# A transformer kernel on one core: routing steps reordered, expert rings of six, the shared expert spread over the expert pairs, and 64-key products widened to 128 columns in the second attention layer

## What was changed

The first attention's VectorE list has the routing's normalisation at the head of a step and the taking of the logits ahead of the normalisation of the attention; the first search for slots runs one step earlier. The ring of gathered rows goes from 4 to 6 and gathers run five pairs ahead; the ring of expert weights goes from 8 to 6. The shared expert's steps are put between the expert pairs (products at pair 2, 8, 14, 20, output two pairs on). GpSimd doesn't drain at the end of the expert phase. In the second attention the two 64-key products (passes 2 and 3), which wrote partitions 0 to 63 and 64 to 127, both write all 128, with 64 zero key columns on one side, and add up; the sum of exponents is split in two, with one half between those passes. The key tile grows to 320 columns, the exponents of the 64 keys move into the space of a weight that is loaded a phase later.

```diff
 KEYS1 = 3 * HALF
+KEYS_WIDE = 5 * HALF
 NEG = -3.0e38
...
                     "probs_masked": 2 if self.causal else 0, "weighted": 1, "attended": 1, "output_ready": 1,
-                    "residual_added": 1, "stats_ready": 1}
+                    "residual_added": 1, "stats_ready": 1, "half_shifted": int(self.shared_kv)}
         if what in by_batch:
...
                     ge(pe, L.sem("maxed"), L.at("maxed", len(L.units) * b + i))
-                t = pe.matmul(m.pS[:, e, KEYS1 * j:KEYS1 * j + KEYS1], q, m.keys1[at, p % 2, 2 * jp + j, b % 2, :],
+                t = pe.matmul(m.pS[:, e, KEYS1 * j:KEYS1 * j + KEYS1], q, m.keys1[at, p % 2, 2 * jp + j, b % 2, 0:KEYS1],
                               start=j == 0, stop=j == 1)
...
         if j == 0:
+            if i == 3:
+                ge(pe, L.sem("half_shifted"), L.at("half_shifted", b + 1))
             ge(pe, L.sem("exp_done"), L.at("exp_done", L.exps * b + min(i, 2)))
         for e, at, out, k in places(b, i, j):
-            pe.matmul(out, k, m.qT[at, p % 2, b % 2, :], start=j == 0, stop=False)
+            pe.matmul(out, k, m.qT[at, p % 2, b % 2, :], start=j == 0 and i < 3, stop=False)
...
             else:
-                side = slice(HALF * (i - 2), HALF * (i - 1))
-                yield e, at, m.pE[side, e, cols], m.keys1[at, p % 2, j, b % 2, T:KEYS1]
+                from_ = T + HALF * (i - 2)
+                yield e, at, m.pE[:, e, cols], m.keys1[at, p % 2, j, b % 2, from_:from_ + T]
         ge(pe, L.sem("maxT_ready"), L.at("maxT_ready", b + 1))
+        spread = m.spread_b if i < 2 else m.spread_halves
         for j in range(4):
-            for e, at, out, k in places(b, i, j):
-                t = pe.matmul(out, m.spread_b[at, j, 0:k.shape[1]], m.maxT[at, b % 2, :], start=False, stop=j == 3)
-        if i != 2:
-            t.then_inc(L.sem("shifted_ready"), 1)
+            for e, at, out, _ in places(b, i, j):
+                t = pe.matmul(out, spread[at, j, :], m.maxT[at, b % 2, :], start=False, stop=j == 3 and i != 2)
+        t.then_inc(L.sem("half_shifted" if i == 2 else "shifted_ready"), 1)
...
-    def weighted(b, sums=range(2)):
+    def weighted(b, sums=range(2), keys=range(2 if L.shared_kv else 1)):
         if 0 in sums:
...
             cols = slice(D * ones, D * ones + T)
-            for c in range(2 if L.shared_kv else 1):
+            for c in keys:
                 for j in range(4):
...
                                       stop=j == 3 and c == (1 if L.shared_kv else 0))
-        if 1 in sums:
+        if 1 in sums and keys[-1] == L.shared_kv:
             t.then_inc(L.sem("weighted"), 1)
...
             passes(k, 2, k + 1, 2)
+            L.of_batch(k - 1, weighted, (1,), (0,))
             passes(k, 3, k + 1, 3)
-            L.of_batch(k - 1, weighted, (1,))
+            L.of_batch(k - 1, weighted, (1,), (1,))
         else:
...
             if L.shared_kv:
-                t = act.activation(m.keys1[:, p % 2, j, :, :].rearrange("r b k -> r (b k)"), m.bank_p[:, 0:2 * KEYS1],
-                                   ACT.Copy, scale=own)
+                k = m.bank_p[:, 0:2 * KEYS1].rearrange("r (b k) -> r b k", b=2)
+                act.activation(m.keys1[:, p % 2, j, :, 0:KEYS1], k, ACT.Copy, scale=own)
+                t = act.activation(m.keys1[T // 2:T, p % 2, j, :, KEYS1 + HALF:KEYS_WIDE], k[T // 2:T, :, T:KEYS1],
+                                   ACT.Copy, scale=own[T // 2:T, :])
             elif L.rope:
...
+    if L.shared_kv:
+        act.activation(m.keys1[:, :, :, :, KEYS1:KEYS1 + HALF].rearrange("r p j b k -> r (p j b) k"),
+                       m.zeros[:, 0:HALF].unsqueeze(1).to_broadcast([T, 16, HALF]), ACT.Copy)
     for k in range(-5, B + (5 if L.routed else 2)):
...
     for k in range(-8, B + (4 if L.routed else 2)):
+        if L.routed:
+            within(k - 3, route_norm, (k - 3) % 2, dve, m, s)
         L.of_batch(k + 1, first_pass, 0)
             within(k + 5, combine_stats, dve, m, s)
-        if L.routed:
-            within(k - 3, route_norm, (k - 3) % 2, dve, m, s)
         if L.rope:
...
         L.of_batch(k + 1, max_pieces)
+        if L.routed:
+            within(k - 3, route_take_logits, dve, m, s)
         if L.rope:
...
             L.of_batch(k + 5, norm)
-            within(k - 3, route_take_logits, dve, m, s)
             within(k - 4, route_weights, (k - 4) % 2, dve, m, s)
             within(k - 3, route_pick, (k - 3) % 2, dve, m, s)
-            if B - 2 <= k < B + 2:
-                first_slots(dve, m, s, range(2 * (k - B + 2), 2 * (k - B + 3)))
+            if B - 3 <= k < B + 1:
+                first_slots(dve, m, s, range(2 * (k - B + 3), 2 * (k - B + 4)))
         if L.shared_kv:
...
 PAIR = 2 * CAP
-ROW_RING, W_RING, OUT_RING, GATHER_RING = 4, 8, 4, 3
+ROW_RING, W_RING, OUT_RING, GATHER_RING = 6, 6, 4, 3
 ROW = D + 2 * E
...
-def shared_vector(dve, nc, m, s):
...
-def shared_scalar(act, nc, m, s):
...
-def shared_tensor(pe, nc, m, s):
...
+SHARED_FIRST, SHARED_STEPS = 2, 6
+def shared_step(p, stage, f, *args):
+    q, at = divmod(p - SHARED_FIRST, SHARED_STEPS)
+    if 0 <= q < QUADS and at == stage:
+        f(q, *args)
+def shared_products(q, pe, m, s):
+    rhs = m.xnT_all[:, 4 * q:4 * q + 4, :].rearrange("d b t -> d (b t)")
+    ge(pe, s("sh_added"), q)
+    pe.matmul(m.pX[0][0:F, 1, :], m.sh_in[:, 0:F], rhs, start=True, stop=True)
+    pe.matmul(m.pX[1][0:F, 1, :], m.sh_in[:, F:2 * F], rhs, start=True, stop=True).then_inc(s("sh_product"), 1)
+def shared_silu(q, act, m, s):
+    act.wait_ge(s("sh_product"), q + 1)
+    act.activation(m.sh_gate[q % 2][:, :], m.pX[0][0:F, 1, :], ACT.Silu).then_inc(s("sh_silu"), 1)
+def shared_hidden(q, dve, m, s):
+    dve.wait_ge(s("sh_silu"), q + 1)
+    dve.tensor_tensor(m.sh_hidden[q % 2][:, :], m.sh_gate[q % 2][:, :], m.pX[1][0:F, 1, :], ALU.mult)\
+       .then_inc(s("sh_hidden"), 1)
+def shared_output(q, pe, m, s):
+    pe.wait_ge(s("sh_hidden"), q + 1)
+    for i in range(4):
+        t = pe.matmul(m.pX[0][:, 1, D * i:D * i + D], m.sh_hidden[q % 2][:, T * i:T * i + T], m.sh_out[:, :],
+                      start=True, stop=True)
+    t.then_inc(s("sh_output"), 1)
+def shared_add(q, dve, m, s):
+    dve.wait_ge(s("sh_output"), q + 1)
+    xq = m.x[:, 4 * q:4 * q + 4, :].rearrange("t b d -> t (b d)")
+    dve.tensor_tensor(xq, xq, m.pX[0][:, 1, :], ALU.add).then_inc(s("sh_added"), 1)
...
     pool.wait_ge(s("e_halves"), 3)
-    for p in range(-3, PAIRS):
-        in_pairs(p + 3, gather)
+    for p in range(1 - ROW_RING, PAIRS):
+        in_pairs(p + ROW_RING - 1, gather)
         in_pairs(p, scatter)
...
         in_pairs(p, second)
+        shared_step(p, 0, shared_products, pe, m, s)
+        shared_step(p, 2, shared_output, pe, m, s)
...
         in_pairs(p + 1, gate)
+        shared_step(p, 1, shared_silu, act, m, s)
...
         in_pairs(p, scale)
+        shared_step(p, 1, shared_hidden, dve, m, s)
+        shared_step(p, 3, shared_add, dve, m, s)
...
 def combine_total(b, pool, m, s):
-    pool.wait_ge(s(f"loaded{b % GATHER_RING}"), 16 * (PAIRS // W_RING + b // GATHER_RING + 1))
+    weights = len(range(b % GATHER_RING, PAIRS, W_RING))
+    pool.wait_ge(s(f"loaded{b % GATHER_RING}"), 16 * (weights + b // GATHER_RING + 1))
     g = m.gathered[:, b % GATHER_RING, :, :]
...
         m.spread_b = sb("spread_b", [128, 4, 128], BF16)
+        m.spread_halves = sb("spread_halves", [128, 4, 128], BF16)
         m.rope_cos, m.rope_sin = sb("rope_cos", [128, 2, T]), sb("rope_sin", [128, 2, T])
...
         m.e_hid, m.e_hidT = experts_region([PAIR, 2, F]), experts_region([F, 2, PAIR])
-        m.slot_out = experts_region([PAIR, OUT_RING, D])
+        m.slot_out = m.probs[:, 0, 0, 0, :].rearrange("r (n d) -> r n d", n=OUT_RING)
         m.gathered = combine_region([T, GATHER_RING, TOPK, D])
-        m.keys1, m.probs_c = combine_region([128, 2, 4, 2, KEYS1]), combine_region([T, 2, 2, 4 * T])
+        m.keys1 = combine_region([128, 2, 4, 2, KEYS_WIDE])
+        m.probs_c = late[:, 1856:1856 + 4096 // 2].rearrange("p (b e n) -> p b e n", b=2, e=2)
         m.roped = {w: rope_region([128, 2, 2, T]) for w in "qk"}
...
             combine_sync(sp, m, s)
-            sp.wait_ge(s("weights_ternary"), len(QUANTISED))
+            sp.wait_ge(s("phases_ended"), 4 * 3)
             sp.dma_start(m.process_w[:, :, :], a["processT"].rearrange("(c p) n -> p c n", p=128))\
...
             experts_gpsimd(pool, nc, m, s)
-            phase_end(pool, s, 2)
+            pool.sem_inc(s("phases_ended"), 1)
+            pool.wait_ge(s("phases_ended"), 4 * 2)
             attention_gpsimd(pool, nc, m, s, L1)
...
             dve.tensor_copy(m.spread_b[:, :, :], m.head_mask[:, :].unsqueeze(2).to_broadcast([128, 4, 128]))
+            for half in range(2):
+                side = slice(HALF * half, HALF * half + HALF)
+                dve.memset(m.spread_halves[side, :, HALF - HALF * half:T - HALF * half], 0.0)
```

(5 more changed lines are left out.)

## The program it belongs to

```python
x = x + L0_xattn(layernorm(x), ctx)          # 16 heads of 8, causal
x = x + L0_ffn(layernorm(x))                 # mixture of experts, below
x = x + L1_xattn(layernorm(x), ctx)          # local attention, below
x = x + L1_ffn(...); x = x + L2_xattn(...); x = x + L2_ffn(...); x = x + L3_xattn(...); x = x + L3_ffn(...)

def _moe_forward(x):                         # E, K, F, C = 64, 8, 96, 64
    topk_w, topk_ids = top_k(softmax(x @ router_w.T), K); topk_w /= sum(topk_w)
    # the first C tokens of each expert, in order, are kept
    y = (silu(xb @ w_gate) * (xb @ w_up)) @ w_down          # xb: [64 experts, 64 rows, 128]
    routed = segment_sum(y[safe] * weight, tok)
    shared = (silu(x @ ws_g) * (x @ ws_u)) @ ws_down
    return routed + shared

def local_xl_attention(q, kv):               # windows of w = 64, extended by previous and next
    # 16 query heads of 8 share one key and one value head; summed over windows, the 3 * 64 keys of every
    # query are window 0, window 0 + window 1, window 1, and the values likewise
    probs = softmax(einsum(cq, extend(k)) / sqrt(dh)); ctx = einsum(probs, extend(v)); return ctx @ Wc
```

## The kernel as it stood

| what | before |
|---|---|
| median of 3 runs | 1392.91 us (1388.08 to 1397.39) |
| profiled execution, its own time | 1383.41 us |
| span of its trace | 1381.7 us |
| busy: TensorE / VectorE / ScalarE / GpSimd | 906.4 / 774.1 / 399.6 / 389.7 us |
| 80 to 240 us (first attention), TensorE busy | 114.0 of 160 us |
| first matmul of the first expert pair in the chain of waits | 317.47 us |
| last matmul of the last expert pair ends | 442.29 us |
| 520 to 680 us (second attention), TensorE busy | 155.2 of 160 us |
| mean granted TensorE clock, 320 to 480 us | 0.50 |

### One profiled run, no edit

The page is one execution under the profiler, slowest core; times in us unless marked ns, Lnnn a source line. Parts: engine busy times, 40 slices in busy tenths (PEclk is TensorE's granted clock), DMA queues, the critical chain, the costliest instruction groups (busy, mean ns, idle before and its releaser), DMA issues.

```text
span 1381.7 us, 29022 instructions
## 1 busy us (share of the span) xinstructions
PE 906.4 (66%) x10959; PEld 643.3 (47%) x10959; DVE 774.1 (56%) x2322; ACT 399.6 (29%) x885; POOL 389.7 (28%) x421
## 2 busy tenths in 40 slices
PE   3876776345444399999995457888665787582313
PEld 1555555223222267777774235777523766430001
DVE  2667675563222335544432773788667278758564
ACT  1333332111111023322310661434265533151000
POOL 2222221013454612551002417777001033300000
PEclk9889786555555569999966555899956555596555
DMA  6900000003441411101000000000000000000001
GB/s 185 347 28 13 9 14 9 13 19 95 125 129 52 151 33 33 33 3 63 3 2 1 0 1 1 2 3 3 2 0 1 1 1 0 0 1 0 0 0 31
DMA packets 37149, 48.62 MB, mean 35 GB/s; under 512 B 5494, under 2 KB 27096, under 8 KB 37020
## 3 DMA queue, kind: packets, MB, share of 16 engines
q1 hardware_dynamic: 33162, 40.25, 9.4%
q0 software_dynamic: 2560, 6.30, 1.5%
q10 hardware_dynamic: 1298, 0.32, 0.1%
HBM read 33.22 MB, written 13.63 MB: 34 GB/s over the span
## 4 chain that ended last, share of the span: by engine, by line
PE 42%; DVE 29%; issue 9%; DVEq 7%; ACT 4%; DMA 4%; POOLq 3%; POOL 2%; ACTq 0%; PEldq 0%; PEld 0%; SPq 0%
PE pX L256 9%; PE pO L329 8%; DVE mx L529 4%; PE pS L241 4%; DMA region<-token_rows,e_token 3%; PE pS L1229 2%; DVE region L1262 2%; DVE region L1260 2%; PE pX L275 1%; DVE amax L803 1%; PE pO L949 1%; PE pS L1078 1%; PE pS L230 1%; DVE bn L602 1%; DVE rden L547 1%
## 5 line engine op out<-in xcount | busy, mean ns | idle before, releaser
L529 DVE TENSOR_REDUCE mx<-pS 128x8 f32<-128x1024 f32 (+1 forms) x128 | 139.4, 1089 | 163.9 <-PE pS L241 99.8
L610 POOL TENSOR_TENSOR rstd<-var,minus_half 128x1 f32<-128x1 f32 (+1 forms) x96 | 54.3, 567 | 371.9 <-DVE var L606 310.8
L427 ACT ACTIVATE probs<-pX 128x1024 f32<-128x1024 f32 x96 | 98.3, 1024 | 133.8 <-PE pX L275 133.6
L256 PE MATMUL pX<-qT,region 32*64 32x128 f32 (+1 forms) x1024 | 94.4, 315 | 6.6 <-ACT probs L427 6.6
L246 PE MATMUL pS<-keys,qT 32*128 32x128 f32 x1024 | 94.4, 335 | 0.0
L256 PE MATMUL pX<-qT,keys 32*128 32x128 f32 x1024 | 91.8, 329 | 3.8 <-ACT probs L427 3.6
L256 PEld LDWEIGHTS pX<-qT,keys 32*128 32x128 f32 x1024 | 77.6, 226 | 27.3 <-issue 23.8
L246 PEld LDWEIGHTS pS<-keys,qT 32*128 32x128 f32 x1024 | 79.7, 232 | 2.6 <-issue 2.5
L256 PEld LDWEIGHTS pX<-qT,region 32*64 32x64 f32 (+1 forms) x1024 | 66.2, 181 | 30.2 <-issue 28.0
L241 PE MATMUL pS<-region,qT 32*128 32x192 f32 x512 | 75.8, 399 | 5.9 <-DVE mx L529 5.5
L547 DVE RECIPROCAL rden<-pO 128x128 f32<-128x128 f32 x48 | 45.9, 957 | 59.5 <-PE pO L329 59.3
(11 more groups left out here) (383 smaller groups left out, 2254.7 us busy)
## 6 DMA issues: line engine op xcount, KB each, us to landing
region<-experts_dram SPq DMA_DIRECT2D x32, 320.0 KB, 3.1
token_results<-zeros SPq DMA_DIRECT2D x1, 8192.0 KB
region<-token_results SPq DMA_DIRECT2D x16, 512.0 KB, 3.3
token_rows<-region SPq DMA_DIRECT2D x16, 128.0 KB, 1.7
process_w<-processT_dram SPq DMA_DIRECT2D x1, 2048.0 KB
out_dram<-x SPq DMA_DIRECT2D x1, 1024.0 KB, 5.1
x<-x_dram SPq DMA_DIRECT2D x1, 768.0 KB, 8.6
ctxT<-ctxT_dram SPq DMA_DIRECT2D x1, 768.0 KB, 10.5
```

Of the source, the lines that this page charges most:

```text
L256: pe.matmul(out, k, m.qT[at, p % 2, b % 2, :], start=j == 0, stop=False)
L427: act.activation(out, m.pE[:, :, :], ACT.Exp, scale=scale).then_inc(L.sem("exp_done"), 1)
L529: dve.tensor_reduce(out, src, AX.X, ALU.max).then_inc(L.sem("maxed"), 1)
L610: pool.tensor_tensor(m.rstd[:, b, :], m.var[:, b, :], m.minus_half[:, 0:1], ALU.pow).then_inc(ready, 1)
```

## Expected

Limits: TensorE's passes in the second attention, the gather loop in the experts, TensorE's wait for a normalisation in the first attention. Savings of 26 + 28 + 8 + 4 + 12 = 78 us gave 1315 us, range 1280 to 1350.

## On the chip

| | before | after |
|---|---|---|
| median | 1390.49 us (1378.69 to 1397.39, 4 runs) | 1286.18 us (1283.10 to 1289.94, 4 runs) |
| profiled execution, its own time | 1383.41 us | 1284.93 us |
| span of its trace | 1381.7 us | 1283.2 us |
| TensorE busy | 906.4 us | 833.3 us |
| mean granted TensorE clock | 0.703 | 0.734 |

What follows compares the result with a forecast made beforehand.

Steps and rivals of the forecast that it cites:

- The expert pairs: Expert stage: six rows close the gather loop every four pairs, GpSimd's issues limit at 2.7 us per pair; 28 us less.
- the 8 us put on for the shared expert's steps: Expert pairs: the shared expert's matmuls delay TensorE, adding about 8 us to the pairs' time.
- the 88 us put on for 32 pairs: Expert pairs: at GpSimd's issue pace of 2.7 us per pair, 32 pairs take some 88 us.
- The start: Start of the expert pairs: they begin when the rows land instead of after the shared expert, 8 us less.
- The drain: End of the expert phase: without the 6.50 us drain the read-back waits for the last scatter alone, 4 us less.
- The first attention: First attention: the router's normalisation, moved ahead, is ready early for TensorE; 0.8 us per batch, 12 us less.
- The second attention: Second attention: TensorE's passes set the pace; widening the two 64-column passes saves 1.6 us per batch, 26 us over 16.
- a widened pass: Second attention, TensorE: a pass widened from 64 to 128 columns was estimated to take 1.5 to 2 us.
- ScalarE had room: Second attention: the wider key copies fall on ScalarE, which was said to have room for them.

## Afterwards

### Why the prediction was right in its total, and where its steps missed

The kernel became 104 us faster by the medians (1390.49 to 1286.18 us), where 78 us were forecast. The main cause is the depth of the ring of buffers into which the rows of the expert pairs are gathered: with that ring alone put back from six to four, the pairs took 128.36 us instead of 84.63 us and the kernel 1332.6 us. The second is the second attention, 38.4 us shorter in the trace. Within the total the errors cancel in part: the gains of these two stages were forecast 25.7 us too low, that of the drain 5.4 us too high, and the term of the first attention came out near its size by luck, for another reason than the one given.

**The expert pairs: right mechanism, the term too small.** It was said that the loop from scaling to the next gather would close every four pairs instead of every two, so that GpSimd's issues set the pace at 2.7 us per pair. They do: 2.65 us in the trace after, and its waits for scaled rows fell from 60.8 to 9.3 us. The size was off, 36 us forecast (28 in the pairs, 8 at the start) against 49.3 measured (41.2 and 8.1). The mis-sized term is above all the 8 us put on for the shared expert's steps, which were to delay TensorE. With these steps in one block ahead of the pairs instead, the pairs took 81.40 us against 84.63 us, and these 3.2 us are less than the 5.3 us of the four gathers that GpSimd had issued ahead of them meanwhile; so the steps cost at most 3.2 us, and no cost of theirs is shown. TensorE had room beside GpSimd: it was busy for 67.7 of the 84.6 us. Most of the rest is the 88 us put on for 32 pairs, which took 84.63 us with the steps among them. The start gained what was said, 8 us: the block puts the first transposition of a pair's rows 8.3 us later.

**The drain: wrong sign.** It was forecast that without GpSimd's drain the read-back would come 4 us earlier. It did, 4.3 us behind the last expert matmul instead of 8.2 us, but the sums of the read-back have drains of their own, and 5.37 us without work stood behind the first addition, where the first of these drains is; with GpSimd's drain put back at the end of the phase it was 0.12 us. With that drain back, the stage from the last expert matmul to the first normalised batch took 18.75 us instead of 20.11 us: leaving it out costs 1.4 us. The step that failed counted the wait as gone with the instruction at which it stood, while GpSimd served it at its next drain.

**The first attention: right size by luck, wrong step.** 12 us were forecast from a normalisation for the router that would no longer keep TensorE waiting, and 9.3 us came; with this normalisation and the taking of the logits back at their old places in VectorE's list the stage was 7.9 to 11.3 us longer. But TensorE's wait for that normalisation was 44.7 us before and 50.2 us after. The normalisation overwrites a row buffer whose store may still be under way. VectorE waited for that store eight times after the change, 4.9 us in all, and the chain of waits shows one of them; why the rest of TensorE's wait stayed is not shown:

```profile
131.06 1.07 DVE region L1532
...
132.15 1.69 DMA token_rows<-region
...
133.94 0.34 DVE region L1462
```

What went away is another wait, for the logits to be taken out of PSUM, 25.6 us before and 0.8 us after; a part came back in the wait for the row maxima, 1.4 us before and 11.6 us after. The prediction had not counted the second step that moved, the taking of the logits. Which of the two steps carries how much was not run separately.

**The second attention: right mechanism, the term mis-sized in three places.** It was said that 64-column products and 192-column score products take turns where 128-column ones overlap, and that widening saves 1.6 us per batch, 26 us in all. At full clock a pass that mixes 64 and 128 columns took 2.58 us, and one of 128 alone 1.31 us. The page "TensorEngine Tiling (Array Packing)" of the Trainium skill, section "Key Properties", says that changing the tiling mode, not just the tile, drains TensorE. The trace agrees in the times, 2.58 and 1.31 us; a drain by itself is no row of it.

First, then, the passes gave more than said, 2.5 us per batch: a widened pass was put at 1.5 to 2 us and took 1.31 us, though the prediction's own reading of a 128-column pass, three quarters of it in 1.04 us, gives 1.4 us. Second, TensorE then waits for others: its idle time in the stretch was 21.0 us with wide products and 7.6 us with narrow ones, mostly for exponents: 15.7 us against 5.1 us, up to 1.76 us at a time in a batch in which four more key copies (363 ns each) stand ahead of them on ScalarE, and 0.57 us in one without copies. The prediction said that ScalarE had room; by its busy time it had, in its order it had not. In these lines of ScalarE's timeline after the change, the exponents at 520.80 follow eight copies:

```profile
516.91 0.58 ACT L412 ACTIVATE region<-pX,head_mask 128x384 f32<-128x384 f32 x1 [0.27 <-PE pX L167]
517.50 0.36 ACT L413 ACTIVATE region<-pX,head_mask 64x128 f32<-64x128 f32 x1
...
520.41 0.36 ACT L413 ACTIVATE region<-pX,head_mask 64x128 f32<-64x128 f32 x1
520.80 1.02 ACT L433 ACTIVATE probs<-pX 128x1024 f32<-128x1024 f32 x1
```

Third, the clock, of which the prediction's sum had nothing. From the first to the last normalisation of the attention's sums the kernel before took 226.3 us at a mean granted clock of 0.86 (this row: span, busy time of the engines, clock, DMA), and the kernel after 188.8 us at 0.96.

```profile
520.52:746.83 226.31, 217.47 (x3902) 166.34 (x3902) 99.93 (x238) 61.19 (x91) 53.69 (x67) 0.86 0.07 21
```

With the products narrow again, but the sum of exponents still split, the passes were as long as before the change (5.17 against 5.12 us per batch at full clock), yet the stretch took 201.5 us, at a clock of 1.00. So of the 37.5 us, widening with its key copies accounts for 12.6 us, and 24.8 us came with the rest of the change and the higher clock. At full clock the narrow kernel's batches are no faster than those of the kernel before (two batches take 28.3 to 28.8 us there, and 28.3 us in the kernel before from 643.13 to 671.45 us), so these 24.8 us are mostly clock: 14.9 of them lie in the last four steps from one normalisation to the next, which took 60.0 us at 0.69 in the kernel before and 45.1 us at 1.00 in the narrow one. With the products wide and the sum in one piece the stretch took 196.1 us at 0.94. In these traces each of the two parts alone goes with a clock of 0.94 or more, where the kernel with neither had 0.86, so they don't add up to a fixed share each.

Open: why the clock was lower in the kernel before. Each of these stretches is one trace, and executions of the kernel before went from 1363.46 us at a mean clock of 0.714 to 1381.00 us at 0.701, so a part of these 24.8 us may belong to the execution that was traced and not to the change.

### What to carry to other kernels

Where a gather, a computation and a scatter close a loop through a ring, count how many items the loop spans: here a deeper ring spread the loop's time over more pairs until the issuing engine's own pace, 2.65 us per pair, was reached, and the shared expert's work beside it then cost 3.2 us at most. The drain that was left out here was paid at the next drain of the same engine, so look for that one before counting its wait as saved. Room on an engine by its busy time does not help a result that stands behind new work in that engine's order.

### What the runs showed of the hardware

GpSimd's first drain behind indirect DMAs took 6.50 us at the end of the phase, in the kernel before and in the run with the drain put back. With that one left out, 5.37 us without work stood at the engine's next drain, behind its first addition.

In the expert pairs TensorE's mean granted clock was 0.51 before the change, nearly all at the lower of its two levels (1.2 and 2.4 GHz), and 0.74 after it. With dense pairs but the shared expert ahead of them it was 0.55, and with the ring at four and the shared expert among them 0.65; so the higher clock goes with the shared expert's matmuls, and the pairs took 81.40 us at 0.55 and 128.36 us at 0.65.

A busy TensorE was no sign of the higher level: from 726 to 734 us, in the second attention of the kernel before, it was busy for 7.61 of 8 us, with no idle time above 0.39 us, at a granted clock of 0.50.
